# A two-block state-space and feed-forward kernel: a new order of its head, and two products brought forward at half width

**Profile.** How to read it: one execution, slowest core, us unless ns; L and a number is a source line. 1 busy time by engine, 2 the same in 40 slices (tenths; PEclk the granted TensorE clock), 3 DMA queues, 4 the chain that set the end, 5 groups by cost and what they waited for, 6 DMA issues and landing times.

```text
span 190.1 us, 2697 instructions; the slowest of 8 cores (188.9 to 190.1 us)
## 1 busy us (share of the span) xinstructions
PE 181.0 (95%) x990; PEld 103.9 (55%) x990; DVE 129.1 (68%) x326; ACT 78.5 (41%) x128; POOL 26.0 (14%) x73
## 2 busy tenths in 40 slices
PE   7999999999999999999999999999999999999930
PEld 7886878565456744454446555544444444445830
DVE  2479699995399969848996445468899542332890
ACT  3128759767897511134537544621211211323100
POOL 1336350011000064400000000011300000000140
PEclk9999999999999999999999999999999999999997
DMA  6999999996000000000000000000000000000012
GB/s 125 317 317 233 299 326 306 355 322 228 0 3 0 0 0 0 5 0 0 0 0 0 3 0 0 0 3 28 28 28 28 0 5 0 0 0 0 5 60 60
DMA packets 3908, 14.67 MB, mean 77 GB/s; under 512 B 561, under 2 KB 1585, under 8 KB 2482
## 3 DMA queue, kind: packets, MB, share of 16 engines
q1 hardware_dynamic: 3888, 14.44, 24.3%
q10 hardware_dynamic: 2, 0.00, 0.0%
HBM read 13.39 MB, written 1.05 MB: 76 GB/s over the span
## 4 chain that ended last, share of the span: by engine, by line
PE 90%; DVE 5%; issue 1%; POOL 1%; POOLq 0%; DVEq 0%
PE ffn L406 32%; PE ffn L407 32%; PE down L522 3%; PE attn L414 2%; PE attn L406 2%; PE down L434 2%; PE down L407 2%; PE attn L407 2%; PE down L406 2%; DVE stats L755 2%; PE down L512 2%; PE down L513 2%; PE attn L422 1%; PE down L422 1%; PE ffn L428 1%
## 5 line engine op out<-in xcount | busy, mean ns | idle before, releaser
L406 PE MATMUL ffn<-h_op,w_f 128*128 128x512 f16 x224 | 84.9, 379 | 0.0
L407 PE MATMUL ffn<-h_op,w_f 128*128 128x512 f16 x224 | 84.9, 379 | 0.0
L682 ACT ACTIVATE full<-ffn,mix_scale 128x512 f32<-128x512 f32 x28 | 19.2, 687 | 69.0 <-PE ffn L407 69.0
L868 DVE TENSOR_SCALAR h_op<-full 128x512 f16<-128x512 f32 x32 | 13.6, 425 | 34.0 <-ACT full L682 33.8
L407 PEld LDWEIGHTS ffn<-h_op,w_f 128*128 128x128 f16 x224 | 21.9, 98 | 26.1
L406 PEld LDWEIGHTS ffn<-h_op,w_f 128*128 128x128 f16 x224 | 21.9, 98 | 25.9
L772 DVE SCALAR_TENSOR_TENSOR h_op<-full,h_op 128x512 f16<-128x512 f32 (+1 forms) x56 | 34.3, 612 | 1.3
L406 PE MATMUL ffn<-x_op,w_f 128*128 128x256 f16 (+1 forms) x96 | 26.5, 308 | 0.0
L407 PE MATMUL ffn<-x_op,w_f 128*128 128x256 f16 (+1 forms) x96 | 26.5, 308 | 0.0
L355 POOL TENSOR_TENSOR var_plus<-mean_var,eps 128x1 f32<-128x1 f32 x26 | 5.5, 213 | 148.3 <-DVE mean_var L757 148.1
L840 DVE SCALAR_TENSOR_TENSOR full<-ffn,gate_scale,full 128x256 f32<-128x256 f32 (+1 forms) x24 | 13.7, 571 | 9.9 <-ACT full L658 9.6
(11 more groups left out here) (101 smaller groups left out, 201.7 us busy)
## 6 DMA issues: line engine op xcount, KB each, us to landing
w_f<-w_dram SPq DMA_DIRECT2D x5, 1024.0 KB, 31.8
h_op<-w_dram SPq DMA_DIRECT2D x4, 1024.0 KB, 12.1
w_spare<-w_dram SPq DMA_DIRECT2D x2, 1024.0 KB, 22.0
x_io<-x_dram SPq DMA_DIRECT2D x4, 256.0 KB, 4.5
out_dram<-x_io SPq DMA_DIRECT2D x8, 128.0 KB, 1.9
bw_sb<-bw_dram SPq DMA_DIRECT2D x2, 256.0 KB, 5.6
rows_sb<-rows_dram SPq DMA_DIRECT2D x1, 256.0 KB, 16.3
cols_sb<-cols_dram SPq DMA_DIRECT2D x1, 17.0 KB, 5.4
```

The source lines that it names most:

```text
L406: pe.matmul(bank, w, hi(op)[:, k, cols], start=start, stop=False)
L407: return pe.matmul(bank, w, lo(op)[:, k, cols], start=False, stop=stop)
L682: act.activation(full[n % UNIT_BUFS][:, :], mix_bank(t, n)[:, :], ACT.Gelu, scale=mix_scale[:, layer, c:c + 1]).then_inc(gelu_done, 1)
L868: dve.tensor_scalar(hi(op)[part], full[n % UNIT_BUFS][:, :], 2.0 ** power, None, ALU.mult).then_inc(g_hi, 1)
```

**Old kernel.**

| | us |
|---|---|
| median of 3 runs | 192.06 |
| lowest, highest | 191.93, 192.42 |
| profiled execution, its own time | 191.91 |
| span on the slowest core (core 5) | 190.1 |
| PE busy | 181.0 |
| DVE busy | 129.1 |
| ACT busy | 78.5 |
| POOL busy | 26.0 |

**Task.**

```python
x = x + ln(ssm(ln(x)))            # 16 x 512 x 256, layer norm over 256
x = x + ln(ffn(ln(x)))
# ssm: u = x @ B.T;  h[l] = A * h[l-1] + u[l] along the 512 steps;  h @ W.T + b
# ffn: h = silu((x @ w1.T) * s1) * ((x @ w2.T) * s2)      256 -> 1024
#      h = gelu((h @ h1.T) * t1);  h = gelu((h @ h2.T) * t2)   1024 -> 1024, twice
#      (h @ w3.T) * s3                                      1024 -> 256
# w1, w2, h1, h2 and w3 hold only -1, 0 and 1
```

**Patch.** On TensorE the last ten dummies go and the two-wide bias product stands in their place; the second half's first transposes follow the two drives directly; both parts of t1's first drive are done in the head and none before the sixth up step. Their results share one bank and are copied in one go. Ahead of the second half's transposes stand half-width products (first 256 columns) of outputs 0 and 3 with the third matrix, for its first two blocks; the head mixes later do only the other 256 columns of these. On VectorE the statistics of t0's second half and of t1's first half come ahead of the second normalisation. t1's first load is issued before two smaller ones.

```diff
--- before.py
+++ after.py
@@ -55,6 +55,7 @@
     PASS_STEPS = sum(UP_STEPS)
     MIXES = 2 * KH
     HEAD_MIXES = 4
+    EARLY_MIXES, EARLY_PARTS = (0, 3), 2
     UNIT_BUFS = 4
     LAG = 3
 
@@ -239,7 +240,9 @@
         def drive_bank(t, h, c):
 
             if t.par and h == 0:
-                return (ffn[3], attn[0])[c][:, 0:HL]
+                return ffn[3][:, c * HL:(c + 1) * HL]
+            if c and h == 0:
+                return ffn[2][:, 0:HL]
             return (attn, down)[c][h][:, 0:HL]
 
         def y_bank(t, j):
@@ -263,7 +266,7 @@
         UP_CHECKS = {11: 0, 12: 1}
         MIX_CHECKS = ({3: 2, 4: 3, 11: 4, 12: 5, 13: 6, 14: 7}, {4: 8, 5: 9, 6: 10})
 
-        WARM = (26, 18, 10)
+        WARM = (26, 18)
 
         def both_passes(eng, one_pass):
 
@@ -299,9 +302,9 @@
                     load_x(t0, 0)
                     load_x(t0, 1)
                     sp.dma_start(bw_sb[:, 0, :, :], bw[:, 0, :, :]).then_inc(b_loaded, 16)
+                    load_x(t1, 0)
                     sp.dma_start(cols_sb[:, :], cols).then_inc(cols_loaded, 16)
                     sp.dma_start(bw_sb[:, 1, :, :], bw[:, 1, :, :]).then_inc(w_out_loaded, 16)
-                    load_x(t1, 0)
                     load_w(0)
                     load_w(1)
                     load_w(2)
@@ -440,7 +443,7 @@
                 def up(t, i):
                     if t.par == 0:
                         if i == 1:
-                            pe.wait_ge(drive_copied, KD * exact + 1)
+                            pe.wait_ge(drive_copied, exact + 1)
                         if i % KH == 0:
                             pe.wait_ge(x_split, half_no(t, i // KH))
                         if i >= 4:
@@ -486,16 +489,26 @@
                         mm = mix_product(t, n, k)
                     mm.then_inc(mix_done, 1)
 
+                def early_mixes(t, k):
+
+                    pe.wait_ge(h0_split, up_no(t, k))
+                    if not exact:
+                        pe.wait_ge(w_cast, CASTS_UP + k + 1)
+                    for n in EARLY_MIXES:
+                        product(mix_bank(t, n)[:, 0:HL], H1 + k * HID + n * P, h_op[0], k, half_cols(0),
+                                k == 0, False)
+
                 def head_mixes(t, k):
-                    if k == 0:
-
-                        pe.wait_ge(drive_copied, KD * exact + KD)
 
                     pe.wait_ge(h0_split, h0_no(t, k))
                     if not exact:
                         pe.wait_ge(w_cast, CASTS_UP + k + 1)
                     for n in range(HEAD_MIXES):
-                        mm = mix_product(t, n, k)
+                        if n in EARLY_MIXES and k < EARLY_PARTS:
+                            mm = product(mix_bank(t, n)[:, HL:L], H1 + k * HID + n * P, h_op[0], k, half_cols(1),
+                                         False, False)
+                        else:
+                            mm = mix_product(t, n, k)
                         if k == KH - 1:
                             mm.then_inc(mix_done, 1)
 
@@ -533,22 +546,21 @@
                     bias(ffn[j], 1)
                 keep_warm(down[1], WARM[1])
                 turn(attn[0], normed, t0, 0, turn1_done, ln1_out)
-                keep_warm(down[1], WARM[2])
+                bias(down[0], 2)
                 if not exact:
                     pe.wait_ge(b_loaded, 16)
                 for c in range(KD):
                     drive(t0, 0, c)
+                turn(attn[1], normed, t0, 1, turn1_done, ln1_out)
                 if not exact:
                     pe.wait_ge(w_out_loaded, 16)
-                readout(t0, 0, (0,))
-                turn(attn[1], normed, t0, 1, turn1_done, ln1_out)
-                readout(t0, 0, (1,))
-                readout(t0, 1, range(KD))
+                for j in range(J // 2):
+                    readout(t0, j, range(KD))
                 turn(turn1_bank(t1, 0), proj, t1, 0, turn1_done, ln1_out)
                 for c in range(KD):
                     drive(t0, 1, c)
-                bias(down[0], 2)
-                drive(t1, 0, 0)
+                for c in range(KD):
+                    drive(t1, 0, c)
                 turn(attn[0], normed, t0, 0, turn2_done, ln2_out)
                 for j in blocks_of(1):
                     readout(t0, j, range(KD))
@@ -558,7 +570,8 @@
                     pe.wait_ge(w_cast, CASTS_UP)
                 for i in range(UP_STEPS[0]):
                     if i == SECOND_HALF:
-                        drive(t1, 0, 1)
+                        for k in range(EARLY_PARTS):
+                            early_mixes(t0, k)
                         turn(attn[1], normed, t0, 1, turn2_done, ln2_out)
                     up(t0, i)
                     if i >= KH + LAG:
@@ -641,11 +654,12 @@
                     act.activation(hi(x_op)[:, :, half_cols(h)], attn[h][:, :].rearrange("p (k n) -> p k n", k=KD),
                                    ACT.Copy, scale=2.0 ** A_X).then_inc(x_hi, 1)
 
-                def drive_copy(c):
-
-                    act.wait_ge(drive_done, KD * (half_no(t1, 0) - 1) + c + 1)
-                    act.wait_ge(state_ready, KD * (half_no(t0, 1) - 1) + c + 1)
-                    act.activation(state[:, c, 0:HL], drive_bank(t1, 0, c), ACT.Copy).then_inc(drive_copied, 1)
+                def drive_copy():
+
+                    act.wait_ge(drive_done, KD * half_no(t1, 0))
+                    act.wait_ge(state_ready, KD * half_no(t0, 1))
+                    act.activation(state[:, :, 0:HL], ffn[3][:, :].rearrange("p (k n) -> p k n", k=KD),
+                                   ACT.Copy).then_inc(drive_copied, 1)
 
                 def silu(t, i):
                     c, _, cols = up_part(t, i)
@@ -703,8 +717,8 @@
                 if not exact:
                     for n in range(CASTS_UP // 2, CASTS_UP):
                         cast_w(n)
-                drive_copy(0)
                 turn2_hi(t0, 0)
+                drive_copy()
                 if not exact:
                     cast_w(CASTS_UP)
                     cast_w(CASTS_UP + 1)
@@ -712,7 +726,6 @@
                 for i in range(UP_STEPS[0]):
                     up(t0, i)
                     if i == SECOND_HALF - 1:
-                        drive_copy(1)
                         turn2_hi(t0, 1)
                     for c in UP_CASTS.get(i, ()):
                         if not exact:
@@ -790,7 +803,7 @@
 
                         dve.wait_ge(state_ready, no - KD)
                     if t.par and h == 0:
-                        dve.wait_ge(drive_copied, KD * exact + c + 1)
+                        dve.wait_ge(drive_copied, exact + 1)
                     else:
                         dve.wait_ge(drive_done, no)
                     dve.tensor_tensor_scan(state[:, c, half_cols(h)], a_sb[:, c:c + 1].to_broadcast([P, HL]),
@@ -902,13 +915,16 @@
                 if not exact:
                     dve.memset(warm[:, :], 1.0).then_inc(warm_made, 1)
                     dve.memset(bad[:, :], 0.0).then_inc(bad_zeroed, 1)
-                for h in range(2):
-                    for j in blocks_of(h):
-                        ln1_stats(t0, j)
-                    for j in blocks_of(h):
-                        ln1(t0, j)
+                for j in blocks_of(0):
+                    ln1_stats(t0, j)
+                for j in blocks_of(0):
+                    ln1(t0, j)
+                for j in blocks_of(1):
+                    ln1_stats(t0, j)
                 for j in blocks_of(0):
                     ln1_stats(t1, j)
+                for j in blocks_of(1):
+                    ln1(t0, j)
                 if not exact:
                     dve.wait_ge(cols_loaded, 16)
                 scan(t0, 0, 0)
```

**Forecast.** The prediction took TensorE to bound the kernel from about 20.9 us on, with the head before it setting the start. It summed 192.06 + 1.9 - 0.3 + 0 = 193.7 us, took 193.4, range 191.3 to 194.8.

**After the run.**

| | before | after |
|---|---|---|
| median of 5 runs, us | 192.06 | 194.47 |
| lowest, highest | 191.93, 192.42 | 194.36, 194.75 |
| span of the slowest core | 190.1 | 192.7 |
| PE busy on that core | 181.0 | 182.8 |

A forecast was written before the change was run, and what follows sets the result against it.

The forecast's parts named there:

- The rule: Opening of the head: bias products with one row of operands do not help TensorE's rate to rise.
- The delay: End of the head: the scans and all behind them start about 1.9 us later.
- 0.9 us more for the bias: Head, at 8.8 us: the moved bias takes about 2.1 us, 0.9 more than the dummies it replaces.
- Some 3 us on most cores: Head: the bias in the dummies' place delays the rise of TensorE's rate by some 3 us on most cores.
- The 0.3 us to be given back: Head: statistics in VectorE's idle time and the shorter TensorE list give back at most 0.3 us.
- The discount for cores that rise early: Final step: 193.7 us lowered to 193.4, since cores that rise early lose nothing.
- The middle: Break before the second half's transposes: up products resume about 1.3 us later, about 0.9 and 0.3 come back; sum about zero.
- The drive product does not merely change places: Middle to head: the forecast said the drive product of 1.03 us merely changes places.

**Why the forecast of a loss was right, and what it mis-sized.**

**The main cause is that TensorE stays longer at half rate.** The change puts a bias product with one row of operands (1x512) where ten dummy matmuls of full height stood, 8.8 us into the kernel, when most cores are still at the lower rate. The rate then rises near 14 to 16 us on the slow cores, where before it rose near 9 to 12 on all cores but one. So both drive products run at half rate, and on the latest cores also the transposes and part of the readout. The first up product, with which the dense part of the kernel begins, starts 2.6 us later on the latest core (24.23 us against 21.60), and the kernel takes 2.4 us more (194.47 against 192.06). With the dummies put back and the bias late, the changed kernel took 192.41 us. With the bias early but its operands made 128 rows tall, it took 192.14. The swap alone, in the kernel before, took 194.06. Without the half-width early products the changed kernel took 194.10.

**The rule was read from the trace of before, and held.** The forecast took its rule from one observation: TensorE had been busy without a break from 1 us, with bias products at 3.9 to 5.9 us, and yet doubled its rate only near 10 us on the profiled core (10.3 in the forecast), so one-row products do not help it rise. That observation alone did not prove it. The tall bias shows it: same columns, same place, nearly the same length (1.92 us on the latest core against 2.07), and no core is left behind. The rival, that the loss is only the bias's own 0.8 us more at half rate (2.07 against the dummies' 1.27), falls with the same run, which still pays 0.65 of it. The rate can rise while a one-row product runs: on core 1 of the changed kernel it did so near 8.9 us, inside the moved bias, and that core's span is 189.6 us in both traces.

The page "TensorE: Matmul & The Clock Gate" of the Trainium skill, section "Part 1: The HAM clock gate", puts matmuls start to start at N/1.2 GHz cold and about N/2.4 GHz warm. The traces agree: the early dummies of 128 columns take 0.11 us each and up products of 256 columns follow each other every 0.11. The same section says that throttled is the default state and that activity releases it, and that the moment is not tied to the kernel's start. That agrees with a rise that differs from core to core: at about 4 us on core 0 before, near 11.8 on core 2.

**The delay was mis-sized.** The forecast had the two scans behind the drives start 1.9 us later. On core 5 the first one did, by 1.86 us (12.95 against 11.09), but the chain needs both, and the second began 2.70 us later (14.58 against 11.88). The forecast had the parts for this: 0.9 us more for the bias and 0.84 more for each of two drive parts make 2.6; its 1.9 is about one drive part short. That term should have been 2.7.

**"Some 3 us on most cores" was wrong in both halves.** The rise was late on fewer cores and by more: in the profiled execution on three of eight (near 13.7, 15.2 and 16.5 us, where the latest before was 11.8), in all five runs on 15 of 40. Two cores still rose near 8.9 us and three near 4. The loss comes all the same, since one late core sets the time and each run had two to four.

**The 0.3 us to be given back was not there on the cores that count.** Moving the statistics helps only where VectorE is the later of the two. On a slow core VectorE was already idle and waited 3.02 us for the first drive; from the second drive part to the first up product the changed kernel took 10.99 us there (12.63 to 23.62, core 5), and the kernel before with the swap alone 10.89 (12.63 to 23.52, core 2). On cores whose rate rose at 4 to 5 us the gain is real, even larger than forecast (first up product at 20.03 us on core 0 against 20.78), and the metric never sees it.

**The discount for cores that rise early was wrong.** The sum came to 193.7 us and was lowered to 193.4 "since cores that rise early lose nothing". The time is that of the slowest core: with two to four of eight late in every run, early ones lower nothing. That 193.4 and the 194.47 measured lie only 1.1 us apart is no merit of this step: the sum before it was nearer.

**The middle was forecast rightly in its sum.** The middle is the stretch in which TensorE breaks off its up steps for the transposes of t0's second half, counted from the first up product to the third head mix. The early products, the half-width ones that the change puts ahead of these transposes, wait for a split that VectorE makes behind two normalisations, and hold up the transposes; TensorE resumed its up products 1.35 us later (forecast 1.3) and had it all back by the third head mix (18.19 us after the first up product, against 18.17). Without the early products that stretch took 17.89 us: together with the drive and the copy that left the middle they are a tie, alone they cost 0.3.

**The drive product does not merely change places.** The forecast put its move from the middle into the head at nothing. The traces show the price: the changed kernel with the dummies put back took 192.41 us, 0.4 more than before. Take two cores on which the first drive starts at 9.61 us: the first up product starts at 21.05 there (core 2) and at 20.63 in the kernel before (core 6), 0.42 later. Between them t1's drive parts take 1.83 us from start to the next product's start in place of 0.96, which is 0.87 more, and the rest of the new order takes 0.45 back. The middle is 18.2 us in both. In the changed kernel the bias has also left its late place, where it held TensorE for 1.05 us; that outweighs this cost: at full rate it takes 10.87 us from the first drive to the first up product (core 3), against 11.02 before (core 6).

What stays open: no run took this move back alone, so the 0.4 us rests on the traces; and on one core another wait, told below, comes on top.

**What to carry to other kernels.**

While TensorE is still at half rate, look at what each product in the opening puts on its rows, not only at whether the engine is busy: a one-row product (a bias by a row of ones) in place of full-height dummies cost 0.8 us itself here, and on some cores it delayed the rise for everything behind it. Keep such products until the rate has risen, or give them operands of full height. And read the head on every core, the latest one above all, since the rise comes at a different time on each and the slowest core is the metric.

**What the runs showed of the hardware that was not expected.**

**The granted clock in the profile does not show the half rate of the opening.** On core 2 of the changed kernel (busy time by window, with PEclk, the granted clock; PEld is TensorE's loading of weights), PEclk is 1.00 while the products of 9 to 15 us take twice their later time:

```profile
core 2: us, PE busy (x) PEld busy (x) DVE busy (x) ACT busy (x) POOL busy (x), PEclk, DMA share, GB/s
...
9.00:15.00 6.00, 6.00 (x14) 3.67 (x15) 1.85 (x4) 0.46 (x1) 1.80 (x7) 1.00 0.99 313
15.00:25.00 10.00, 9.64 (x50) 7.99 (x48) 7.43 (x20) 7.32 (x10) 3.06 (x8) 1.00 0.86 260
```

There only the duration of a known shape tells the level, 2.08 us against 1.03 for the same four f32 pieces, that is 1.2 against 2.4 GHz. Once the rate has risen, PEclk does show a fall, as the next trace has it.

**A core that rises early can fall back, and the one-row bias then stands in a half-rate stretch again.** In the changed kernel without its early products, core 3 ran at full rate from about 4 us (18 dummies in 1.18 us) and stood idle for 1.09 us before its first transposes; from there on every product takes twice as long (PE):

```profile
4.88 1.18 PE L535 MATMUL down<-warm 128*128 128x128 f16 x18
7.15 1.12 PE L417 MATMUL attn<-ident,normed 128*128 128x128 f32 x4 [1.09 <-DVE normed L772]
8.20 2.07 PE L431 MATMUL down<-b_row,ones_row 1*128 1x512 f32 x2
10.20 2.08 PE L425 MATMUL attn<-xT,bw_sb 128*128 128x256 f32 x4
12.06 1.91 PE L425 MATMUL ffn<-xT,bw_sb 128*128 128x256 f32 x4
```

and here the granted clock (0.50, behind POOL's busy time) agrees with the durations:

```profile
8.00:13.00 5.00, 5.00 (x11) 2.76 (x10) 2.80 (x9) 0.60 (x1) 2.65 (x8) 0.50 1.00 300
```

Its first up product starts at 22.85 us. With the tall bias, core 2 fell in the same way after an idle time of 0.61 us, but there the rate was back near 10.5 us, inside the first drive, in place of near 14, and its first up product starts at 20.57. That agrees with the main cause, on one core each and after idle times that differ. Why these two cores fell is open: other early cores stood idle as long (0.76 us on core 4 with the dummies put back) and kept their rate.

**Work moved into idle time can bring a wait for a transfer with it.** The statistics of t1's first half now stand ahead of t0's second normalisation, and t1's load is not always there. With the dummies put back, on core 5 (DVE),

```profile
9.74 0.43 DVE L769 BATCH_NORM_STATS2 stats<-x_io 128x6 f32<-128x256 f32 x1 [2.03 <-DMA x_io<-x_dram]
...
11.45 0.68 DVE L810 TENSOR_TENSOR_SCAN state<-cols_sb,attn 128x256 f32<-128x256 f32 x1
```

VectorE waited 2.03 us for it. Though that core's rate had risen by 4 us, its first up product started only at 21.47, later than on cores 0 and 2, which rose near 9 us and started it at 21.05. This is one core of one trace; no run took the wait away.
